# Delta mixer: the 4x4 diagonal blocks inverted in closed form, and the engine orders around them redone

## The chip, the cores and the metric

The kernel runs on one NeuronCore of a Trainium2 chip. The metric is the device time of one execution in microseconds (us), the median of three runs for the kernel before.

## What is computed

The program is a small two-layer network on 4096 tokens of 128 channels: six encoder layers, a mixture of experts, a delta-rule mixer with filters and a gate, and a second mixture. Only the delta rule is changed. Cut to what matters (16 sequences of 256 tokens, 4 heads of 32 channels, chunks of 32 tokens):

```python
def _delta_rule_chunkwise(q, k, v, beta, chunk=32):
    q, k = _l2norm(q), _l2norm(k)
    v, kb = v * beta[..., None], k * beta[..., None]
    M = where(strict_lower, kb_chunk @ k_chunk.T, 0.0)      # 32x32 of each chunk and head
    T = solve_triangular(eye + M, eye, lower=True, unit_diagonal=True)   # (I + M)^-1
    u, w = T @ v_chunk, T @ kb_chunk
    def step(S, xs):                                         # over the chunks, in order
        attn = where(incl_lower, q_i @ k_i.T, 0.0)
        u_adj = u_i - w_i @ S
        return S + k_i.T @ u_adj, q_i @ S + attn @ u_adj
```

## The kernel before

Tokens go through the mixer (`delta_mixer`) in groups of 512, two sequences side by side, with 8 chunks each. So a group has NQ = 16 pairs of sequence and chunk, and with 4 heads 64 matrices of 32x32; a tile such as `MT`, `CT`, `X`, `T` (128 x 16 x 32) holds them all, head h on partitions 32h to 32h+31. There are 8 groups. Everything is written out without a loop: each engine has a function `iteration(j)`, called for j = 0 to 11, in which four groups are at different stages:

- **a** (j): the input is turned, projected to q, k, v and beta, and convolved (`turn_input`, `queries`, `keys`, `values`, `betas` on TensorE, PE; `padded`, `gated`, `beta`, `squares` on ScalarE, ACT; `convolve`, `turn_qk`, `sums` on VectorE, DVE), and GpSimd (POOL) takes the power -1/2 of the sums (`norms`, tile `rn`);
- **b** (j-1): `normalise`, key products (`key_products`), the mask tiles `CT` on POOL (`coupling`), and the inverse begun;
- **c** (j-2): the inverse finished;
- **d** (j-3): the recurrence over 8 chunks. For each n: PE `solve` (U = X R, line 1556), ACT copies U (`solved`), PE `update` (state, line 1567), ACT copies S (`state`), PE `key_state` (line 1544), DVE subtracts and transposes (`residual`, tiles RT and R), and the next `solve` waits for that. The pieces of a, b and c are put between these as filling.

Each engine takes its instructions strictly in the order of its own `iteration`, so what is written earlier holds up what is written later. The inverse of I + M in the kernel before: M is split by masks into a 2x2 level, a 4x4 level and the far rest. The 2x2 inverse is I - C0 (`first_columns` on DVE, with a transpose into `T`, line 1974); PE multiplies C1 by it (`couple_rows`, line 1479), ACT copies the product to `Z` (line 1784), PE multiplies again (`inverse_rows`, line 1492), DVE subtracts (`rows`). That is the inverse of the 4x4 blocks. Then the far rest: one product (`far_rows`, 1504), and three rounds of squaring and applying (`square_and_apply` twice, 1521; `apply_fourth`, 1533), after which `whole_columns` writes X. A PE function over a group issues 64 matmuls; each is an f32 product, which the trace shows as two passes of a weight load and a matmul. So `couple_rows` and `inverse_rows` are 128 such pairs of instructions each.

Before the loop POOL builds masks for six block sizes, and DVE reduces them.

## Time and profile before

| what | value |
|---|---|
| time, median of 3 runs (lowest to highest) | 2692.67 us (2692.12 to 2693.56) |
| the profiled execution: its own time, its span | 2693.48 us, 2691.7 us |
| mean granted TensorE clock, whole span | 0.932 |
| busy: PE matmul, PE weight load, DVE, ACT, POOL | 2311.8, 1553.6, 1671.2, 1056.9, 989.3 us |
| the mixer in the span | from about 1885 to about 2310 us |

How to read it: the busy times are of the whole program, of which the mixer is about a sixth; its limits have to be read from its own stretch. Matmul ends are modelled, PE busy time is not PE at its peak, and the page's chain of work that ended last covers only the tail of the program.

### The profile page before, as it was taken

Reading aid. Unit: us, or ns where it says so; the run is one execution under the profiler, and the core shown is the slowest. Engines: PE = TensorE matmul, PEld = TensorE weight load, DVE = VectorE, ACT = ScalarE, POOL = GpSimd, SP = SyncE. Lnnn points to the kernel's source line nnn. Section 1 sums busy time; section 2 is a strip of 40 time slices with the busy share of each in tenths; the row PEclk is TensorE's granted clock in tenths of the full one; section 3 lists DMA queues with packets and bytes.
Section 4 is the critical chain, followed back from the end, with each engine's and each line's share of the span. In section 5 each row is a group of like instructions: output and inputs, shape, how many; then the busy total and the mean of one; then the engine's idle time right before and its main releaser. Section 6 shows DMA issues by size and latency. Waiting matters only on the chain. (4 is left out here: it accounts for less than half of the span.)

```text
span 2691.7 us, 70969 instructions
## 1 busy us (share of the span) xinstructions
PE 2311.8 (86%) x30608; PEld 1553.6 (58%) x30608; DVE 1671.2 (62%) x4041; ACT 1056.9 (39%) x1948; POOL 989.3 (37%) x891
## 2 busy tenths in 40 slices
PE   1899999999999999999999599998466766778698
PEld 0566666666666666666666366665255556533365
DVE  2576667666766676677667355555555553278576
ACT  3334333433443344334333233333333332365465
POOL 2145444554445444545454401010312120177211
PEclk9999999999999999999999799999677776789799
DMA  4000000000000000100000000000000000200000
GB/s 146 2 2 2 2 2 2 1 2 2 2 2 2 1 2 2 48 2 2 2 2 2 1 1 1 1 1 1 1 4 4 4 4 4 89 0 0 1 17 17
DMA packets 13798, 25.41 MB, mean 9 GB/s; under 512 B 2224, under 2 KB 10800, under 8 KB 12720
## 3 DMA queue, kind: packets, MB, share of 16 engines
q1 hardware_dynamic: 13488, 20.87, 2.1%
q8 instruction: 244, 4.00, 0.6%
q14 instruction: 66, 0.54, 0.1%
HBM read 18.77 MB, written 2.10 MB: 8 GB/s over the span
## 5 line engine op out<-in xcount | busy, mean ns | idle before, releaser
L768 DVE TENSOR_TENSOR enc_sm<-enc_b_sc,enc_cm 128x2048 f32<-128x2048 f32 x192 | 440.0, 2292 | 269.3 <-PE enc_b_sc L448 268.9
L678 ACT ACTIVATE enc_hid<-enc_b_b,wts_cols 128x512 f32<-128x512 f32 x192 | 132.0, 687 | 292.6 <-PE enc_b_b L578 292.6
L463 PE MATMUL enc_b_o<-enc_sm,enc_vx 128*32 128x128 f32 x6144 | 225.2, 275 | 19.4 <-DVE enc_sm L768 19.4
L463 PEld LDWEIGHTS enc_b_o<-enc_sm,enc_vx 128*32 128x32 f32 x6144 | 159.5, 109 | 109.3 <-issue 107.7
L448 PE MATMUL enc_b_sc<-enc_qx,enc_kf 32*128 32x256 f32 x3072 | 220.0, 400 | 0.0
L589 PE MATMUL enc_b_a<-wts_mats,enc_hid 128*128 128x128 f32 x1536 | 213.1, 282 | 0.0
L589 PEld LDWEIGHTS enc_b_a<-wts_mats,enc_hid 128*128 128x128 f32 x1536 | 187.5, 192 | 41.0 <-issue 25.6
L578 PE MATMUL enc_b_b<-enc_h1T,wts_mats 128*128 128x512 f32 x384 | 205.7, 618 | 3.0 <-ACT enc_h1T L717 1.6
L448 PEld LDWEIGHTS enc_b_sc<-enc_qx,enc_kf 32*128 32x128 f32 x3072 | 138.7, 184 | 91.0 <-issue 86.6
L1208 DVE TENSOR_TENSOR moe_hid<-moe_b_v,moe_act 128x512 f32<-128x512 f32 x128 | 88.4, 691 | 147.2 <-ACT moe_act L1128 147.2
L373 POOL TENSOR_TENSOR enc_ksq<-enc_k 128x512 f32<-128x512 f32 x48 | 50.0, 1042 | 312.1 <-ACT enc_k L692 312.1
L1093 PEld LDWEIGHTS moe_b_y<-wts_mats,moe_hid 128*128 128x128 f32 x1024 | 133.0, 192 | 53.6 <-issue 52.7
L1128 ACT ACTIVATE moe_act<-moe_b_g 128x512 f32<-128x512 f32 x128 | 76.5, 597 | 219.0 <-PE moe_b_v L1083 218.9
L841 DVE TENSOR_SCALAR enc_y<-enc_h,enc_mv,enc_rstd 128x128 f32<-128x128 f32 x192 | 158.5, 885 | 1.1 <-POOL enc_rstd L385 1.1
L380 POOL TENSOR_SCALAR enc_h<-enc_h,enc_mv,enc_rstd 128x128 f32<-128x128 f32 x192 | 150.5, 798 | 5.0
L1223 DVE SCALAR_TENSOR_TENSOR moe_acc<-moe_b_y,moe_rw,moe_acc 128x128 f32<-128x128 f32 x480 | 134.8, 344 | 25.3 <-PE moe_b_y L1093 24.0
L674 ACT ACTIVATE enc_osb<-enc_b_o,enc_epsb 128x256 f32<-128x256 f32 x192 | 91.2, 475 | 119.3 <-PE enc_b_o L468 67.8
L823 DVE TENSOR_TENSOR enc_h<-enc_b_a,enc_h 128x512 f32<-128x512 f32 x48 | 33.2, 692 | 167.0 <-PE enc_b_a L589 159.8
L1093 PE MATMUL moe_b_y<-wts_mats,moe_hid 128*128 128x128 f32 x1024 | 135.2, 275 | 0.0
L377 POOL TENSOR_TENSOR enc_rstd<-enc_veps,enc_mhalf 128x4 f32<-128x4 f32 x48 | 48.9, 1019 | 229.2 <-DVE enc_veps L834 229.2
L1083 PE MATMUL moe_b_g<-moe_xT,wts_mats 128*128 128x512 f32 x256 | 132.1, 598 | 0.8 <-ACT moe_xT L1118 0.8
L1083 PE MATMUL moe_b_v<-moe_xT,wts_mats 128*128 128x512 f32 x256 | 131.5, 595 | 0.0
(340 smaller groups left out, 5186.7 us busy)
## 6 DMA issues: line engine op xcount, KB each, us to landing
wts_mats<-in_enc_mats SPq DMA_DIRECT2D x6, 768.0 KB, 11.2
fir_tz<-in_dlt_long SPq DMA_DIRECT2D x4, 1024.0 KB, 9.0
wts_rows<-in_enc_rows SPq DMA_DIRECT2D x6, 448.0 KB, 11.9
top_resid<-in_x SPq DMA_DIRECT2D x8, 256.0 KB, 4.9
wts_mats<-in_moe_up SPq DMA_DIRECT2D x1, 2048.0 KB, 7.9
out_y<-moe_row SPq DMA_DIRECT2D x8, 256.0 KB, 2.3
wts_mats<-in_moe_down SPq DMA_DIRECT2D x1, 1024.0 KB, 10.0
late_up<-in_moe_up SPq DMA_DIRECT2D x1, 576.0 KB, 10.6
```

The lines of the kernel that those rows point to most:

```text
L380: pool.tensor_scalar(h2[:, t, :], h2[:, t, :], mv[:, 1, t, 0:1], rstd[:, 1, t:t + 1], ALU.subtract, ALU.mult).then_inc(y2_step, 1)
L448: ins = pe.matmul(b_sc[:, r, 256 * f:256 * f + 256], kf[rows_r, b, f, t * P:(t + 1) * P], qx[rows_r, b, f, :, t * P:(t + 1) * P], start=Tr ...
L463: ins = pe.matmul(where[r], vx[:, b, t, 8 * f + 2 * r + par, :], sm[:, t % 2, r, 2 * f + par, :], start=(f == 0 and par == 0), stop=(par = ...
L578: pe.matmul(b_b[:, :], mats[:, layer(it), C_W1 + f * P:C_W1 + (f + 1) * P], h1T[:, :], start=True, stop=True).then_inc(hid_done, 1)
L589: ins = pe.matmul(b_a[:, t * D:(t + 1) * D], hid[:, f, t * P:(t + 1) * P], mats[:, layer(it), C_W2 + f * D:C_W2 + (f + 1) * D], start=(f = ...
L674: act.activation(osb[:, t % 2, :], b_o[:, 0:2 * P], ACT.Identity, bias=epsb[:, :]).then_inc(o_ready, 1)
L678: act.activation(hid[:, f, :], b_b[:, :], ACT.Relu, bias=cols[:, layer(it), K_BF1 + f:K_BF1 + f + 1]).then_inc(hid_ready, 1)
L768: dve.tensor_tensor(sm[:, t % 2, :, :, :], b_sc[:, :, :].rearrange("p r (j i) -> p r j i", j=4), cm[:, :].unsqueeze(1).unsqueeze(1).to_bro ...
L841: ins = dve.tensor_scalar(y1[:, t, :], h[:, t, :], mv[:, 0, t, 0:1], rstd[:, 0, t:t + 1], ALU.subtract, ALU.mult)
L1083: last = pe.matmul((b_v, b_g)[i][n % 2][:, :], up[:, e, i, f, :], xT[:, g % 2, :], start=True, stop=True)
L1093: last = pe.matmul(b_y[ge % 2][:, t * D:(t + 1) * D], hid[:, n % 3, t * P:(t + 1) * P], down[:, e, f, :], start=(f == 0 and t == 0), stop= ...
L1223: dve.scalar_tensor_tensor(out=acc[:, g % 2, t, :], in0=y, scalar=wt, in1=acc[:, g % 2, t, :], op0=ALU.mult, op1=ALU.add).then_inc(acc_ste ...
```

## The change

The 4x4 blocks are inverted without PE products of 32x32. All lower entries of the 4x4 blocks of every chunk are first gathered into a tile `near` of 128 x 16 x 4 (`near_blocks`, a sum over the 8 blocks of a row), two matmuls with fixed 0/1 matrices bring the next row's and the row after the next's entries to each partition (`spread_rows`), five small DVE operations apply the closed form, and one multiplication by the block mask spreads the result to 128x512 (`near_inverse`), straight into `GX`. `couple_rows`, `inverse_rows`, `coupled`, `first_columns` and `rows` go; one of three mask products on POOL goes.

The orders change too. `far_rows` moves from stage c to stage b. On PE the squarings come one or two steps earlier, `attend` pieces later. On DVE `near_inverse` stands ahead of `residual(g_d, 6)`, `turn_far` is first, and the last two taps of the short filter stand behind `sums`, after `residual(g_d, 7)`. On ACT the first `squared` stands ahead of state 2, `squares` ahead of state 7. In the setup POOL builds three mask sizes in place of six and two permutation matrices, for which PE waits before its first instruction.

```diff
@@ setup, POOL
-            for l in range(LEVELS + 1):
-                size, count = 2 ** l, P >> l
+            for i, size in enumerate((1, BL, CH)):
...
+            step(pool.memset(next_row[:, :], 0.0))
+            step(pool.memset(third_row[:, :], 0.0))
+            pool.affine_select(out=even, in_=even, compare_op=ALU.not_equal, fill=1.0, base=-1,
+                               pattern=[[-2, P // 2]], channel_multiplier=1).then_inc(shifts, 1)
+            pool.affine_select(out=pair, in_=pair, compare_op=ALU.not_equal, fill=1.0, base=-2,
+                               pattern=[[-BL, P // BL], [0, 2]], channel_multiplier=1).then_inc(shifts, 1)
@@ PE
+            def spread_rows(g):
+                pe.wait_ge(near_ready, g + 1)
...
+                flat = near[:, :, :].rearrange("p c j -> p (c j)")
+                pe.matmul(b_x[:, 0:NQ * BL], next_row[:, :], flat, start=True, stop=True)
+                pe.matmul(b_x[:, NQ * BL:2 * NQ * BL], third_row[:, :], flat, start=True, stop=True).then_inc(spread_done, 1)
-            def couple_rows(g, q):
-            def inverse_rows(g, q):
...
             pe.wait_ge(bw_ready, 1)
+            pe.wait_ge(shifts, 2)
@@ ACT
-            def coupled(g):
-                act.wait_ge(z_done, g + 1)
-                act.activation(Z[:, :, :].rearrange("p c n -> p (c n)"), b_z[:, :], ACT.Copy).then_inc(z_ready, 1)
@@ DVE
-            def first_columns(g):
+            def near_blocks(g):
+                dve.wait_ge(ct_ready[0], g + 1)
+                dve.tensor_reduce(near[:, :, :], CT[:, 0, :, :].rearrange("p c (b j) -> p c j b", j=BL), AX.X, ALU.add
+                                  ).then_inc(near_ready, 1)
+            def near_inverse(g):
+                dve.wait_ge(spread_done, g + 1)
...
+                dve.tensor_tensor(step4[:, :, 0:2], next_near[:, :, 2:4], near[:, :, 1:2].to_broadcast([P, NQ, 2]), ALU.mult
+                dve.tensor_tensor(near[:, :, 2:4], near[:, :, 2:4], step4[:, :, 0:2], ALU.subtract).then_inc(inv4_step, 1)
+                dve.tensor_tensor(step4[:, :, 2], third_near[:, :, 3], near[:, :, 2], ALU.mult).then_inc(inv4_step, 1)
+                dve.tensor_tensor(near[:, :, 3], near[:, :, 3], step4[:, :, 2], ALU.subtract).then_inc(inv4_step, 1)
+                dve.tensor_tensor(inv4[:, :, :], eye4[:, :].unsqueeze(1).to_broadcast([P, NQ, BL]), near[:, :, :], ALU.subtract
+                dve.tensor_tensor(GX[:, 1, :, :].rearrange("p c (b j) -> p c b j", j=BL),
+                                  inv4[:, :, :].unsqueeze(2).to_broadcast([P, NQ, CH // BL, BL]),
+                                  same[:, 0::BL].unsqueeze(1).unsqueeze(3).to_broadcast([P, NQ, CH // BL, BL]), ALU.mult
+                                  ).then_inc(x1_ready, 1)
+                dve.transpose(T[:, :, :].rearrange("p c n -> p (c n)"), GX[:, 1, :, :].rearrange("p c n -> p (c n)")
-            def rows(g):
@@ DVE iteration, its end
                 if in_d:
                     residual(g_d, 7)
                 if in_c:
-                    whole_columns(g_c)
                     residual(g_c, 0)
                 if in_a:
                     sums(g_a)
+                if in_b:
+                    short_filter(g_b, (3, 4))
+                if in_a:
                     convolve(g_a, 2, (0, 1, 2), pad_v, conv_v)
```

How the orders change at the two places that matter. First PE, from chunk 6 of the recurrence to the start of the next iteration, where all four stages run. Before (1492 is `inverse_rows`, 1604 and 1617 `turn_values` and `turn_short`, 1579 `attend`, 1430 `turn_input`; 1556, 1567, 1544 are solve, update, key_state; 1533 `apply_fourth`):

```order
L1567 MATMUL dlt_c<-dlt_U,dlt_kn 32x32 x8
L1533 MATMUL dlt_y<-dlt_GX,dlt_Fb 32x32 x32
L1544 MATMUL dlt_o<-dlt_kbq,dlt_S 32x64 x8
L1533 MATMUL dlt_y<-dlt_GX,dlt_Fb 32x32 x32
L1556 MATMUL dlt_c<-dlt_R,dlt_X 32x32 x8
L1604 MATMUL dlt_k<-top_ident,dlt_vpad 128x128 x4
L1617 MATMUL dlt_k<-top_ident,dlt_sf 128x128 x4
L1579 MATMUL dlt_o<-dlt_AT,dlt_U 32x32 x16
L1492 MATMUL dlt_y<-dlt_Z,dlt_X 32x32 x64
L1556 MATMUL dlt_c<-dlt_R,dlt_X 32x32 x8
L1430 MATMUL dlt_x<-top_ident,top_x 128x128 x4
```

The same place in the changed kernel (1565, 1542, 1554 are update, key_state, solve; 1501 is `far_rows`, 1615 `turn_short`, 1577 `attend`, 1442 `turn_input`):

```order
L1565 MATMUL dlt_c<-dlt_U,dlt_kn 32x32 x8
L1501 MATMUL dlt_z<-dlt_T,dlt_CT 32x32 x32
L1542 MATMUL dlt_o<-dlt_kbq,dlt_S 32x64 x8
L1501 MATMUL dlt_z<-dlt_T,dlt_CT 32x32 x32
L1554 MATMUL dlt_c<-dlt_R,dlt_X 32x32 x8
L1615 MATMUL dlt_k<-top_ident,dlt_sf 128x128 x4
L1577 MATMUL dlt_o<-dlt_AT,dlt_U 32x32 x16
L1554 MATMUL dlt_c<-dlt_R,dlt_X 32x32 x8
L1442 MATMUL dlt_x<-top_ident,top_x 128x128 x4
```

The 64 matmuls of `inverse_rows` are gone from between `attend` and the next iteration's first solve, `far_rows` has taken the place of `apply_fourth`, and `turn_short` follows directly on the last solve.

Second DVE, around the 4x4 blocks. Before (1996 and 2003 apply the second squaring, 1971 and 1974 are `first_columns`, 1920 the short filter, 2020 and 2024 `residual`, 1926 `turn_qk`):

```order
L1996 TENSOR_TENSOR dlt_GX<-dlt_GX,dlt_z 128x256
L2003 STREAM_TRANSPOSE dlt_Fb<-dlt_GX 128x512
L1914 SCALAR_TENSOR_TENSOR dlt_conv<-dlt_pad,top_taps,dlt_conv 128x512 x2
L1971 TENSOR_TENSOR dlt_X<-dlt_eye,dlt_CT 128x512
L1974 STREAM_TRANSPOSE dlt_T<-dlt_X 128x512
L1920 SCALAR_TENSOR_TENSOR dlt_sf<-dlt_vpad,top_ftaps,dlt_sf 128x512 x2
L2020 TENSOR_TENSOR dlt_RT<-dlt_vbT,dlt_o 128x32 x2
L2024 STREAM_TRANSPOSE dlt_R<-dlt_RT 128x64
L1926 STREAM_TRANSPOSE dlt_qk_tq<-dlt_conv 128x1024
```

In the changed kernel (2016 is `whole_columns`, 1973 to 1990 `near_inverse`, 2027 and 2031 the residual of chunk 6, 1921 `turn_qk`):

```order
L2016 TENSOR_TENSOR dlt_X<-dlt_GX,dlt_y 128x512
L1973 TENSOR_TENSOR dlt_step<-dlt_x,dlt_near 128x16x2
L1976 TENSOR_TENSOR dlt_near<-dlt_near,dlt_step 128x16x2
L1978 TENSOR_TENSOR dlt_step<-dlt_x,dlt_near 128x16
L1980 TENSOR_TENSOR dlt_near<-dlt_near,dlt_step 128x16
L1982 TENSOR_TENSOR dlt_inv<-dlt_eye,dlt_near 128x64
L1985 TENSOR_TENSOR dlt_GX<-dlt_inv,dlt_same 128x512
L1990 STREAM_TRANSPOSE dlt_T<-dlt_GX 128x512
L2027 TENSOR_TENSOR dlt_RT<-dlt_vbT,dlt_o 128x32 x2
L2031 STREAM_TRANSPOSE dlt_R<-dlt_RT 128x64
L1921 STREAM_TRANSPOSE dlt_qk_tq<-dlt_conv 128x1024
```

Seven operations and `whole_columns` now stand directly ahead of the residual for which the recurrence waits.

## Rows read from the trace of the kernel before

**Rows 1.** Timeline: start us, us, engine, line, count [idle before, releaser]; solves and one residual.

```profile
2112.32 0.24 DVE L2024 STREAM_TRANSPOSE dlt_R<-dlt_RT 128x64 f32<-128x64 f32 x1
2118.58 0.33 PE L1556 MATMUL dlt_c<-dlt_R,dlt_X 32*32 32x32 f32 x16
2125.01 0.44 PE L1556 MATMUL dlt_c<-dlt_R,dlt_X 32*32 32x32 f32 x16 [1.71 <-DVE dlt_R L2024]
...
2141.94 0.37 PE L1556 MATMUL dlt_c<-dlt_R,dlt_X 32*32 32x32 f32 x16 [0.69 <-DVE dlt_R L2024]
...
2153.46 0.43 PE L1556 MATMUL dlt_c<-dlt_R,dlt_X 32*32 32x32 f32 x16
2157.55 0.43 PE L1556 MATMUL dlt_c<-dlt_R,dlt_X 32*32 32x32 f32 x15
2163.24 0.33 PE L1556 MATMUL dlt_c<-dlt_R,dlt_X 32*32 32x32 f32 x16
...
2284.51 0.44 PE L1556 MATMUL dlt_c<-dlt_R,dlt_X 32*32 32x32 f32 x16
```

**Rows 2.** One stretch of 43 us by engine: busy, count; last PEclk, DMA, GB/s.

```profile
2102.00:2145.00 43.00, 30.14 (x1302) 22.99 (x1295) 25.88 (x56) 14.86 (x40) 9.57 (x4) 0.77 0.02 4
```

**Rows 3.** DMA queues from 1975 to 2260 us: packets, MB, share.

```profile
q8 instruction: 70, 1.15, 1.6%
```

**Rows 4.** Timeline of PE, two neighbouring gaps.

```profile
2131.18 0.54 PE L1465 MATMUL dlt_k<-dlt_kbq,dlt_kT 32*32 32x64 f32 x24 [1.32 <-issue]
...
2135.03 0.70 PE L1521 MATMUL dlt_y<-dlt_GX,dlt_Fb 32*32 32x64 f32 x24 [1.88 <-issue]
```

**Rows 5.** Timeline, a longer gap of PE and the DVE operation ahead of it.

```profile
2105.99 0.71 DVE L1974 STREAM_TRANSPOSE dlt_T<-dlt_X 128x512 f32<-128x512 f32 x1
2106.81 0.71 PE L1479 MATMUL dlt_z<-dlt_T,dlt_CT 32*32 32x32 f32 x62 [3.03 <-issue]
```

**Rows 6.** Groups by line, 1975 to 2260 us: busy us, mean ns, idle before.

```profile
L1492 PE MATMUL dlt_y<-dlt_Z,dlt_X 32*32 32x32 f32 x896 | 12.9, 220 | 3.6 <-issue 3.6
L1479 PE MATMUL dlt_z<-dlt_T,dlt_CT 32*32 32x32 f32 x801 | 11.7, 208 | 23.0 <-issue 18.7 <-DVE dlt_T L1974 4.3
```

**Rows 7.** Timeline, POOL's power and the residual of chunk 1.

```profile
2117.29 5.86 POOL L1410 TENSOR_TENSOR dlt_rn<-dlt_ss,dlt_mhalf 128x32 f32<-128x32 f32 x1 [26.47 <-DVE dlt_ss L1934]
...
2124.39 0.28 DVE L2020 TENSOR_TENSOR dlt_RT<-dlt_vbT,dlt_o 128x32 f32<-128x32 f32 x2
```

**Rows 8.** Timeline, sums, short filter and the transposes of the filtered values.

```profile
2106.63 1.50 DVE L1920 SCALAR_TENSOR_TENSOR dlt_sf<-dlt_vpad,top_ftaps,dlt_sf 128x512 f32<-128x512 f32 x2
2115.77 1.22 DVE L1931 TENSOR_REDUCE dlt_ss<-dlt_sq 128x32 f32<-128x1024 f32 x1 [2.07 <-ACT dlt_sq L1764]
2115.37 1.06 PE L1617 MATMUL dlt_k<-top_ident,dlt_sf 128*128 128x128 f32 x4
```

**Rows 9.** Timeline of PE, one half of a squaring.

```profile
2135.92 1.94 PE L1521 MATMUL dlt_z<-dlt_GX,dlt_Fb 32*32 32x64 f32 x64
```

**Rows 10.** DVE: a group of 128x512 operations, and a small one of the setup.

```profile
L2009 DVE TENSOR_TENSOR dlt_X<-dlt_GX,dlt_y 128x512 f32<-128x512 f32 x7 | 4.8, 688 | 3.0 <-PE dlt_y L1533 3.0
1910.13 0.18 DVE L2104 TENSOR_TENSOR dlt_couple<-dlt_compact 128x32 f32<-128x32 f32 x1
```

**Rows 11.** Timeline, the start of the mixer and its masks.

```profile
1885.88 1.09 PE L1430 MATMUL dlt_x<-top_ident,top_x 128*128 128x128 f32 x4 [8.57 <-POOL dlt_bw L1374]
1887.36 1.14 POOL L1391 TENSOR_SCALAR_AFFINE_SELECT dlt_full<-dlt_ones 128x128 f32<-128x128 f32 x1
1904.49 0.36 DVE L2092 TENSOR_REDUCE dlt_eye<-dlt_full 128x32 f32<-128x128 f32 x1
1910.40 5.43 POOL L1410 TENSOR_TENSOR dlt_rn<-dlt_ss,dlt_mhalf 128x32 f32<-128x32 f32 x1 [1.97 <-DVE dlt_couple L2104]
```

**Rows 12.** Timeline, the power of the next two groups.

```profile
1942.59 5.87 POOL L1410 TENSOR_TENSOR dlt_rn<-dlt_ss,dlt_mhalf 128x32 f32<-128x32 f32 x1 [14.16 <-DVE dlt_ss L1934]
...
1981.52 5.86 POOL L1410 TENSOR_TENSOR dlt_rn<-dlt_ss,dlt_mhalf 128x32 f32<-128x32 f32 x1 [19.78 <-DVE dlt_ss L1934]
```

More of the change, by code:

```diff
@@ L1654, in iteration @@
                     solve(g_d, 2)
+                if in_a:
+                    keys(g_a)
+                if in_d:
+                    update(g_d, 2)
+                if in_c:
+                    square_and_apply(g_c, 0, 2, p3_done)
+                if in_d:
+                    key_state(g_d, 3)
+                if in_c:
+                    square_and_apply(g_c, 1, 2, p3_done)
+                if in_d:
+                    solve(g_d, 3)
                     for m in range(0, 2):
@@ L1658, in iteration @@
                 if in_d:
[L1659 to L1671 removed]
                     update(g_d, 3)
[L1673 removed]
+                    for m in range(2, 3):
                         attend(g_d, m)
                     key_state(g_d, 4)
[L1676 removed]
                 if in_a:
@@ L1680, in iteration @@
                 if in_d:
+                    solve(g_d, 4)
+                    for m in range(3, 4):
+                        attend(g_d, m)
+                if in_d:
                     update(g_d, 4)
                 if in_c:
-                    square_and_apply(g_c, 0, 2, p3_done)
+                    apply_fourth(g_c, 0)
                 if in_d:
@@ L1686, in iteration @@
                 if in_c:
-                    square_and_apply(g_c, 1, 2, p3_done)
+                    apply_fourth(g_c, 1)
                 if in_d:
                     solve(g_d, 5)
+                if in_b:
+                    spread_rows(g_b)
+                if in_d:
+                    for m in range(4, 5):
+                        attend(g_d, m)
+                if in_d:
+                    update(g_d, 5)
                 if in_a:
@@ L1693, in iteration @@
                 if in_d:
-                    update(g_d, 5)
-                if in_b:
-                    couple_rows(g_b, 0)
-                if in_d:
                     key_state(g_d, 6)
                 if in_b:
-                    couple_rows(g_b, 1)
+                    turn_values(g_b)
                 if in_d:
                     solve(g_d, 6)
-                    for m in range(4, 6):
+                    for m in range(5, 6):
                         attend(g_d, m)
@@ L1890, in iteration @@
                 if in_d:
+                    state(g_d, 6)
+                    solved(g_d, 6)
+                if in_a:
+                    beta(g_a)
+                    squares(g_a)
+                if in_d:
+                    state(g_d, 7)
                     solved(g_d, 7)
-                if in_a:
-                    squares(g_a)
                 if in_b:
+                    far(g_b)
                     keep_values(g_b)
@@ L2029, in iteration @@
                 if in_c:
-                    rows(g_c)
+                    turn_far(g_c)
                 if in_b:
@@ L2064, in iteration @@
                 if in_c:
-                    applied(g_c, ALU.add, p3_done, sq4_ready, w2_ready)
-                    turn_square(g_c, p3_done, sq4_ready, f4_ready)
-                if in_a:
-                    convolve(g_a, 1, (1, 2), pad_k, conv_k)
+                    whole_columns(g_c)
                 if in_b:
-                    first_columns(g_b)
-                    short_filter(g_b, (3, 4))
+                    near_inverse(g_b)
                 if in_d:
@@ new lines, in _ @@
+            dve.tensor_tensor(tmp[:, 2, :], full[:, 2, :], upper[:, 1, :], ALU.mult).then_inc(masks2, 1)
+            dve.wait_ge(masks2, 3)
+            for dst, src in ((couple[:, 0, :], tmp[:, 0, :]), (strict[:, :], tmp[:, 1, :]), (causal[:, :], tmp[:, 2, :]),
+                             (eye[:, :], full[:, 0, :]), (same[:, :], full[:, 1, :])):
+                dve.tensor_reduce(dst, src.rearrange("p (h i) -> p i h", h=HD), AX.X, ALU.add).then_inc(const_ready, 1)
+            dve.wait_ge(const_ready, 5)
```

248 lines of the change are left out of this document (103 added, 145 removed).

## The prediction

> **What bounds the mixer now.** I read the windows view of the mixer first, then the timeline of one full iteration (all four stages a to d at work), then the groups of lines and the DMA queues of that stretch. The iteration is measured from first solve to first solve, 2118.58 to 2163.24: 44.7 us [rows 1]. In such a stretch no engine is full: PE is busy 30.1 of 43 us, DVE 25.9, and PE's granted clock is 0.77 on average [rows 2], so it moves between its levels of 1.2 and 2.4 GHz. What sets the pace is the recurrence (solve, copy, update, copy, key_state, subtraction, transposition, eight times) with filling between its steps, and two things stretch it.
>
> The first is the instruction stream. In 285 us, 6.4 iterations, 70 blocks of instructions arrive by DMA, 1.15 MB, so 16.4 KB each and 11 for an iteration [rows 3]. An iteration of PE before has about 1400 pairs of a weight load and a matmul; 11 blocks for 1400 pairs is 128 pairs a block. In the timeline PE stops inside runs of equal matmuls, where nothing can be waited for, and between the gaps at 2131.18 and 2135.03 lie 24+16+32+16+40 = 128 pairs, so 3.85 us for one block with gaps of 1.32 and 1.88 us at its ends [rows 4]. I take these gaps as PE waiting for its own instructions. By the same spacing 11 blocks need 11 x 3.85 = 42 of the 44.7 us.
>
> The second is queue order. PE's gap of 3.03 us before `couple_rows` is booked as issue, but T ends on DVE at 2106.70 and PE begins at 2106.81 [rows 5]: PE waits for DVE, which has two convolution taps ahead of `first_columns`.
>
> The Trainium skill (Runtime: NRT & Kernel Launch, Instruction fetch mechanics) says the opposite of my first point: fetching is hidden, since instructions are dispatched more slowly than they arrive. The gaps of [rows 4] speak against it here; what it would make of the change is a rival below.
>
> **The change in a full iteration.** Gone on PE are 2 x 128 pairs, 18% of the stream. Their execution is 12.9/7 = 1.8 us and 11.7/6.3 = 1.9 us [rows 6], and with them go two of eleven blocks. `far_rows` only moves. The two new products are 4 pairs of passes, some 0.3 us. I follow the recurrence from the residual of chunk 7 round to it, with the durations of the trace.
>
> *Residual 7 to solve 1.* Before: the residual ends at 2112.56 and solve 1 starts at 2125.01, 12.45 us, because `sums` starts late (2115.77, after 2.07 us of waiting for squares [rows 8]), POOL then takes 5.86 us [rows 7], and chunk 1's residual stands behind `normalise` on DVE. After: squares come before state 7, so `sums` follows at once: 0.24 + 1.4 us, POOL 5.86, `normalise` 2 x 0.69, residual 0.55, in all 9.6 us on DVE's side. On PE `turn_short` now waits for the short filter behind `sums`: 0.24 + 1.4 + 1.5 = 3.2 us [rows 8], a new wait of about 2.9 us that before is none. Behind it: `turn_short` 1.06 [rows 8], attends 0.65, solve 0.44, two transposition blocks 1.3, update 0.44, key_state 0.65 and two halves of a squaring, 1.94 each at the low clock [rows 9]: 3.3 + 8.4 = 11.7 us, at the high clock about 9. The slower of the two sides is 9.6 to 11.7; I take 11.0: **-1.5** (-2.8 to -0.7).
>
> *Solve 1 to solve 4*, 16.9 us before [rows 1]: 32 pairs of attends leave, `turn_far` is no longer ahead of the key transposes (0.7 us), but state 4 now stands behind the second `squared` on ACT, which waits for DVE's `applied` behind `attention` (+0.9). **-1.3** (-3 to +0.5).
>
> *Solve 4 to solve 6*, 11.5 us before [rows 1]: the 3.03 us gap goes, and so do the two halves of `couple_rows`. In their place residual 6 stands behind `whole_columns` 0.69 [rows 10], the seven operations and 0.55 of its own. Five small ones at 0.18 [rows 10] with a handover of 0.05 each are 1.15, the spread 0.69 and the transpose 0.71 [rows 5, 10]: 3.25 us + 0.55, and solve 6 at 4.2 us after solve 5, or 4.8 with a late spread. The sum over a 128x512 tile, `near_blocks`, is half of the 1.22 us of [rows 8] and stands ahead of a convolution. **-2.3** (-4 to 0).
>
> *Solve 6 to solve 7*, 4.1 us before [rows 1]: state 7 stands behind `beta` and `squares` on ACT, and squares wait for the 1.25 us transpose `turn_qk` on DVE; state 7 comes some 3.2 us after residual 6 in place of 1.9, and 128 pairs of `far_rows` fill. 5.2 us: **+1.1** (+0.5 to +2).
>
> Sum -4.0 us an iteration, to 40.7 us (9 blocks would allow 9 x 3.85 = 34.7). Five such iterations: **-20** (ends -40 and +9; the parts share their causes, and 8.1 us, two blocks of 4.06 each, is the most a shorter stream gives).
>
> **Start.** PE begins at 1885.88 once `bw` is there [rows 11]; now it waits until POOL has built everything. From 1887.36, where POOL's first mask starts, stand six mask operations, two memsets and two more selects; the first of them takes 1.14, the later ones less [rows 11]. Between 5 and 8 us; I take 5.6, so PE begins at 1893: +7.0. DVE's reduction of the masks runs from 1904.49 to 1910.31 before POOL's power starts at 1910.40 [rows 10, 11]; three products and five reductions of 0.3 to 0.36 and one difference are 3.0 in place of 5.8: -2.8. **+4.2** (+3 to +6).
>
> **Filling up.** From power to power it is 32.2 us (1910.40 to 1942.59) and 38.9 (to 1981.52) [rows 11, 12]; there `couple_rows`, its copy on ACT (ahead of `gated`) and `inverse_rows` (ahead of the next `turn_input`) lie in the path. Following DVE's new queue from one power to the next gives 26 to 27 for the first; for the second I take 34. **-11** (-4 to -15).
>
> **Running out.** 2163.24 to 2284.51 holds the last full iteration and the two with stages b to d and c to d [rows 1]. The first of the two loses the same 256 pairs and, without stage a, has less new waiting: -5. The other loses `far_rows`, 128 pairs: -2.5. **-7.5** (-3 to -12). The last, 25 us of bare recurrence, stays. Nothing behind the mixer changes.
>
> Sum: +4.2 - 20 - 11 - 7.5 = -34.3. Against the profiled execution's 2693.48 that is 2659.2; its time lies 0.8 above the median of the runs, so **2658 us**.
>
> **Rivals.**
> A. *The instruction stream is the whole bound.* For it: 42 of 44.7 us by the spacing of [rows 4]. Against: gaps booked to DVE's R and T [rows 1, 5]. Then each of the 16 blocks saved (8 groups x 256 pairs) gives 3.5 to 4.06 us, 56 to 65, less 4.2: 2632 to 2641.
> B. *The stream is hidden*, and the gaps inside runs have another cause that stays. Then what goes is execution, 3.7 us, and the 3.03 us wait, and the new waits (2.9 at `turn_short`, 1.9 beyond the old step at residual 6, 0.9 at state 7) cost 5.7: 1.0 us gained in each of six iterations, 6 in filling up, 4.2 lost at the start: 2685. This is the Trainium skill's rule named above, as this kernel would show it.
> C. *Slower: `near_inverse` on the recurrence.* The removed products covered waits that remain, so that their 3.7 us are not saved, while the 5.7 us are paid in full: 5.7 - 3.03 = +2.7 in each of seven iterations and +4.2, so 2716. It decides when a full iteration takes over 46 us; DVE, with 25.9 of 43 us busy [rows 2], has room, which speaks against it.
> D. *Nothing to see*: gains of B on two iterations alone, 2690 to 2696.
>
> **Numbers.** Forecast (2642 to 2676) 0.62, A 0.15, B 0.13, C 0.04, D 0.06. The range reaches into half of A and a part of B: 2636 to 2681. A measurement of this kernel can tell about 0.2%, 5.4 us. Faster by more than that: forecast, A and most of B, 0.88; same: the rest of B and D, 0.07; slower 0.05.
>
> **What would show it.** Iterations of 40 to 42 us from first solve to first solve; nine blocks of instructions in each, and gaps inside runs fewer but of the same 1 to 2 us; PE waiting for the short filter before `turn_short`; no 3 us wait before the 32x32 products after update 5, but solve 6 waiting for R; PE's first instruction of the mixer 6 to 8 us later. I am wrong if the iterations stay above 44 us, if the gaps grow as the runs get denser, or if the spread and its seven DVE operations take well over 3.3 us.

## The result, and the profile after

The changed kernel takes 2633.11 us, median of 4 runs (2630.99 to 2636.27), against 2692.39 of the kernel before beside it: ratio 0.9782, 95% interval 0.9765 to 0.9799. It is faster by 59 us where 34 were forecast, and below the forecast's range. Its profiled execution took 2636.27 us, 57.2 less than the one of before; its span is 2634.4 us.

Each of these rows is a stretch of five full groups from first solve to first solve, in the windows view (busy us and count of PE, PE's weight loads, DVE, ACT, POOL; then the granted clock). Before:

```profile
1984.10:2210.00 225.90, 159.98 (x7010) 125.97 (x7003) 131.95 (x290) 81.56 (x209) 47.15 (x21) 0.74 0.02 4
```

After:

```profile
1976.50:2165.60 189.10, 140.09 (x5735) 103.35 (x5738) 142.43 (x312) 77.05 (x203) 46.47 (x16) 0.81 0.02 4
```

45.2 us a group became 37.8. Of these 7.4 us, 4.0 are PE's busy time, for 255 records of products less in each group, and 3.4 its idle time. DVE works more than before (142 against 132 us) in less time.

The timeline of one full group after, read as [rows 1], [rows 4], [rows 8], [rows 10] and [rows 11]:

```profile
1897.63 1.09 PE L1442 MATMUL dlt_x<-top_ident,top_x 128*128 128x128 f32 x4 [15.46 <-POOL dlt_third_row L1405]
...
2047.85 0.25 DVE L2031 STREAM_TRANSPOSE dlt_R<-dlt_RT 128x64 f32<-128x64 f32 x1
...
2051.03 1.12 PE L1615 MATMUL dlt_k<-top_ident,dlt_sf 128*128 128x128 f32 x4 [2.08 <-DVE dlt_sf L1915]
...
2052.53 0.42 PE L1554 MATMUL dlt_c<-dlt_R,dlt_X 32*32 32x32 f32 x16
...
2056.08 1.06 PE L1519 MATMUL dlt_z<-dlt_GX,dlt_Fb 32*32 32x64 f32 x64
...
2057.33 0.31 PE L1554 MATMUL dlt_c<-dlt_R,dlt_X 32*32 32x32 f32 x11 [0.19 <-DVE dlt_R L2031]
...
2065.27 0.35 PE L1519 MATMUL dlt_y<-dlt_GX,dlt_Fb 32*32 32x64 f32 x10 [0.60 <-issue]
...
2068.74 0.28 PE L1577 MATMUL dlt_o<-dlt_AT,dlt_U 32*32 32x32 f32 x10 [1.63 <-issue]
...
2070.48 1.02 DVE L1966 TENSOR_REDUCE dlt_near<-dlt_CT 128x64 f32<-128x512 f32 x1
...
2070.91 0.33 PE L1554 MATMUL dlt_c<-dlt_R,dlt_X 32*32 32x32 f32 x16
...
2077.11 0.19 DVE L1973 TENSOR_TENSOR dlt_step<-dlt_x,dlt_near 128x32 f32<-128x32 f32 x1 [2.61 <-PE dlt_x L1489]
...
2081.22 0.44 PE L1554 MATMUL dlt_c<-dlt_R,dlt_X 32*32 32x32 f32 x16
...
2089.80 0.42 PE L1554 MATMUL dlt_c<-dlt_R,dlt_X 32*32 32x32 f32 x16
```

The gaps inside runs of equal products are still there, and still 128 pairs of weight load and matmul apart: from 2065.27 to 2068.74 PE issues 128 of them in 3.47 us. `turn_short` waits for the short filter; the 3.03 us wait of [rows 5] is gone. The whole mixer, from POOL's copy into `bw` to the first operation of the next stage, fell from 425.4 to 364.4 us.

### The profile page after: what moved, and what is told of

It is laid out like the page before. It is cut to its first block and busy times, and to the rows that moved or that the text cites. A ratio compares the mean times of both kernels' runs of the same rounds, so it can differ in the third digit from the quotient of the medians.

```text
span 2634.4 us, 66940 instructions
## 1 busy us (share of the span) xinstructions
PE 2286.0 (87%) x28592; PEld 1519.6 (58%) x28592; DVE 1678.0 (64%) x4066; ACT 1050.1 (40%) x1940; POOL 980.0 (37%) x881
## 5 line engine op out<-in xcount | busy, mean ns | idle before, releaser
L589 PEld LDWEIGHTS enc_b_a<-wts_mats,enc_hid 128*128 128x128 f32 x1536 | 187.5, 192 | 41.2 <-issue 25.7
```

Source lines behind the costliest of these rows:

```text
L589: ins = pe.matmul(b_a[:, t * D:(t + 1) * D], hid[:, f, t * P:(t + 1) * P], mats[:, layer(it), C_W2 + f * D:C_W2 + (f + 1) * D], start=(f = ...
```

## The experiments

One table first. "Before there" is the median of the kernel before on the chip of that row. "Mixer" is the stretch just named. "Group" is a quarter of the time from the fourth of the eight powers of `norms` on POOL to the eighth, in which every group is a full one; "clock" is the granted clock there. Both are of the profiled execution. "Blocks" is what PE's instructions of a group make, at 128 pairs of weight load and matmul each. The ratio is to the kernel before on the same chip, from the runs beside each other; it can differ a little from the quotient of the medians.

The kernel before takes 2692 to 2708 us (medians) by chip, and its single executions there lie between 2687 and 2713. So medians of rows with different "before there" can't be set against each other to less than some 16 us. The only trace of the kernel before, the first row, is of an execution of 2693 us, faster than most beside the experiments. Outside the mixer all 18 traces take between 2265 and 2275 us. So a part of what the other chips take longer must be in the mixer, and 425.4 and 45.9 us are low for them: differences to the first row in the columns "mixer" and "group" are low ends. Differences of a group under about 1 us say little, as the four groups of one trace differ among themselves by 0.8 to 6 us.

| kernel | orders | blocks | median us | before there | ratio (95%) | mixer us | group us | clock |
|---|---|---|---|---|---|---|---|---|
| before | old | 11 | 2692.4 | 2692.4 | 1 | 425.4 | 45.9 | 0.75 |
| changed | new | 9 | 2633.1 | 2692.4 | 0.978 (0.977 to 0.980) | 364.4 | 37.8 | 0.82 |
| b_dense1 | old | 9 | 2672.8 | 2708.5 | 0.987 (0.985 to 0.990) | 402.6 | 43.8 | 0.79 |
| b_dense2 | old | 9 | 2679.9 | 2708.5 | 0.991 (0.988 to 0.993) | 403.8 | 43.4 | 0.84 |
| a_far3 | new | 11 | 2685.8 | 2708.5 | 0.993 (0.990 to 0.995) | 411.1 | 44.6 | 0.77 |
| a_dense | new | 9 | 2633.3 | 2708.5 | 0.972 (0.970 to 0.975) | 361.9 | 37.8 | 0.89 |
| closed_old | old | 9 | 2672.9 | 2696.3 | 0.990 (0.986 to 0.994) | 403.8 | 44.8 | 0.69 |
| b_Tearly | old | 11 | 2685.6 | 2696.3 | 0.996 (0.994 to 0.998) | 416.6 | 44.7 | 0.77 |
| a_shifts | new | 9 | 2629.9 | 2696.3 | 0.973 (0.970 to 0.977) | 358.3 | 37.7 | 0.81 |
| a_short | new | 9 | 2641.8 | 2696.3 | 0.979 (0.975 to 0.983) | 370.4 | 38.1 | 0.80 |
| a_less | new | 8 | 2624.4 | 2698.8 | 0.972 (0.968 to 0.976) | 353.6 | 36.5 | 0.83 |
| closed_less | old | 8 | 2676.0 | 2698.8 | 0.991 (0.987 to 0.994) | 405.7 | 45.5 | 0.70 |
| a_dve_old | new but filter | 9 | 2639.0 | 2698.8 | 0.978 (0.974 to 0.981) | 369.4 | 37.6 | 0.82 |
| closed_dve | old but filter | 9 | 2664.2 | 2698.8 | 0.988 (0.984 to 0.991) | 390.4 | 42.7 | 0.76 |
| a_far_old | new but shift | 9 | 2649.5 | 2701.8 | 0.981 (0.978 to 0.984) | 382.6 | 41.4 | 0.77 |
| a_fill_old | new but PE fillers | 9 | 2662.7 | 2701.8 | 0.987 (0.984 to 0.989) | 387.4 | 42.8 | 0.75 |
| closed_dense | old | 9 | 2687.3 | 2701.8 | 0.996 (0.994 to 0.997) | 417.2 | 47.4 | 0.71 |
| a_best | new | 9 | 2633.5 | 2701.8 | 0.976 (0.973 to 0.979) | 358.5 | 37.5 | 0.81 |

### Is it the number of instructions or their execution?

**b_dense1** and **b_dense2** (the loop runs once and twice; the same edit for `b_y` and `Z`):

```diff
-                        ins = pe.matmul(b_z[quad(h), c * CH:(c + 1) * CH], CT[quad(h), 1, c, :], T[quad(h), g % 2, c, :],
-                                        start=True, stop=True)
+                for m in range(1):
+                    ins = pe.matmul(b_z[:, q * SEQ:(q + 1) * SEQ], ident[:, :],
+                                    T[:, g % 2, q * NSTEP:(q + 1) * NSTEP, :].rearrange("p c n -> p (c n)"),
+                                    start=True, stop=True)
```

> The kernel before, with the 64 products of couple_rows and the 64 of inverse_rows of a group replaced by 4 full 128x256 products with the identity (they copy T to b_z and Z to b_y, so the inverse inside a chunk is left out and the output is another). The same engines wait for the same things in the same order. PE's execution stays about what it was (the 256 records of the two steps took 1.8 and 2.0 us a group, the full products should take 1.3 to 1.9 us each), but PE issues 248 pairs of weight load and matmul fewer in a group. Theory 1, the arrival of PE's instructions paces the loop (a block of 128 pairs each 3.5 to 4.1 us): 1.94 blocks fewer in each of 8 groups, 45 to 62 us less, 2630 to 2647 us. Theory 2, what counts is the time in which PE executes: within 6 us of the kernel before. Theory 3, the gain came from the new orders and the wait for T (3.03 us a group): within 6 us of the kernel before, too, since neither is touched.

> As b_dense1, with each of the 4 full products issued twice (8 a group): PE's execution in the two steps is now about twice what it was before (some 3 us a group more than b_dense1), with only 8 pairs a group more. Theory 1: within 8 us of b_dense1, so still 40 to 60 us under the kernel before. Theory 2: 15 to 30 us above b_dense1, and 15 to 30 us above the kernel before.

Measured: 36 us under the kernel before by the medians, less than theory 1's 45 to 62, far more than the 6 of theories 2 and 3. Twice the execution cost 7 us of median and, in the traces, 1.2 us of mixer. So what was removed counted by its number, not by its execution. It bought four fifths of what theory 1 gave it at the least: 36 us, spread over eight groups 4.5 each. The traces have 2.1 for a full group, against the low 45.9 of the first row.

**a_far3** and **a_dense**, the same question asked of the changed kernel (`for m in range(3):` around the loop of `far_rows`; for a_dense two of the full products above ahead of each half):

> The changed kernel, with the 64 products of far_rows in a group issued three times over (the same result written again, nothing left out): 256 pairs more in each group, the number that the change took away. Theory 1: two blocks more in each of 8 groups at 3.5 to 4.1 us, 50 to 66 us more, 2683 to 2699 us. Theory 2: the added execution alone, 2 x 1.85 us a group, less what falls into waits: 15 to 30 us more, 2648 to 2663 us. Theory 3 (orders): the same as theory 2 or less, and the kernel still ahead of the kernel before.

> The changed kernel, with 4 full 128x256 products with the identity added to far_rows in a group (written to b_z and then overwritten, nothing left out): 3 to 4 us more of PE execution a group, as in a_far3, but only 8 pairs more. Theory 1: well under half of a_far3's rise, 0 to 20 us more, 2633 to 2653 us. Theory 2: the same rise as a_far3, 15 to 30 us.

Measured: 53 us over the changed kernel's median for 256 pairs a group, 0 for the same execution in 8 pairs; and these two runs, on one chip, are 53 us apart too. Theory 1 holds here with its number: 6.8 us a group for two blocks. The full products raised the clock from 0.82 to 0.89, and the group stayed at 37.8 us. The timeline of PE in a_far3 shows a block bare:

```profile
2107.50 0.67 PE L1502 MATMUL dlt_z<-dlt_T,dlt_CT 32*32 32x32 f32 x56 [2.37 <-issue]
...
2111.26 1.93 PE L1502 MATMUL dlt_z<-dlt_T,dlt_CT 32*32 32x32 f32 x128 [2.36 <-issue]
...
2115.02 0.37 PE L1502 MATMUL dlt_z<-dlt_T,dlt_CT 32*32 32x32 f32 x9 [1.83 <-issue]
```

Exactly 128 products of one line, with nothing to wait for, stand between two gaps; they execute in 1.93 us and come round every 3.76. In the waits of PE over the four groups the extra pairs show as idle time at their own line (us in total, times, longest), where the changed kernel has 2.9 us:

```profile
PE dlt_z L1502 <- issue: 23.3, 12, 2.6
```

What the gaps are can be read from the packets of the instruction queue (q8, 16.4 KB each), whose starts and ends the traces hold. One such packet of the changed kernel ends at 2067.40 us, and PE goes on at 2068.74. In its four groups all 27 idle times of PE that are booked as issue, 24.8 of 39.8 us of idle time, end 1.2 to 1.6 us after the end of a packet, and none of the 20 booked to another engine does. In a_far3 it is all 35, 49.3 of 52.2 us. In the kernel before it is 23 of 25, 32.6 of 54.5 us; the other two, and by [rows 5] also one of the 23, are the waits of 3.03 us for T. So PE waits in these gaps for its own instructions. In no trace do two packets start less than 3.2 us apart.

The four runs on this chip also price the two halves of the change, beside 2708.5 us of the kernel before: two blocks fewer alone (b_dense1) 36 us, the new orders alone (a_far3) 23 us, both (a_dense) 75 us. Each is worth something alone, and together they are worth 16 us more than the sum of 59.

### Is it the orders?

**closed_old** has the changed kernel's instructions in the old queues:

```diff
 PE, ahead of update 6
-                if in_b:
-                    couple_rows(g_b, 1)
...
+                if in_b:
+                    spread_rows(g_b)
 DVE
                 if in_c:
-                    rows(g_c)
+                    widen(g_c)
...
-                    first_columns(g_b)
+                    near_blocks(g_b)
...
                     sums(g_a)
+                if in_b:
+                    near_inverse(g_b)
```

> The changed kernel's closed form in the orders of the kernel before: near_blocks where first_columns stood, spread_rows behind solve 6 in the place of couple_rows, the five small operations behind sums, the spread over the blocks and its transpose where rows stood, far_rows at the start of the next iteration; PE, ACT and DVE otherwise in the order of before, and the wait for the shift masks moved to their first use. Instructions as in the changed kernel. Theory 1: most of the gain is there, 45 to 60 us under the kernel before (2633 to 2648 us). Theory 3 (the new orders carry the gain): at most half of it, 10 to 30 us under the kernel before. Theory 2: the removed execution, 3.8 us a group less the added 1.3, some 20 us.

Measured: 23 us of median under the kernel before beside it, and 22 us of mixer. That is inside the 10 to 30 of theory 3 and near the 20 of theory 2; theory 1's 45 to 60 fell here, as the other two had fallen with a_far3. So none of the three holds for all runs. Most of the mixer's gain lies outside the full groups, which take 44.8 us, 1.1 under the trace of before; some of it is the start, as this kernel waits for the shift masks only at their first use (first power 21.6 us after `bw`, for 25.0 in the kernel before and 27.4 in the changed kernel). So do closed_less, closed_dve, closed_dense, a_far_old and a_fill_old. By the groups of the traces two blocks fewer are worth 1.1 (closed_old) to 2.1 us (b_dense1) in the old orders and 6.8 in the new ones, the new orders with 11 blocks 1.3, and both 8.2; measured against the low first row, the first three are low ends. I formed theory 4: a group takes the longer of two times, the arrival of its instructions and the chain of waits that the orders set.

> The changed kernel, with the 64 products of apply_fourth in a group replaced by 2 full 128x256 products with the identity (the last power of the inverse is left out of the result): 124 pairs fewer a group, about one block of 128, so that 8 blocks are left of 9. Theory 4, formed after the first eight runs: the time of a group is the larger of two bounds, the arrival of instructions (blocks of 128 pairs) and the chain of waits that the orders set, and by the new orders the arrival is still the larger. Then a group takes some 3.5 to 4.2 us less: 25 to 34 us under the changed kernel. If the chain of the new orders is as long as the arrival: within 10 us of it.

> The same replacement in closed_old (the closed form in the old orders; the last power of the inverse is left out of the result): 8 blocks a group. Theory 4: in the old orders the chain of waits, some 44 us a group, is the larger bound, so that one block fewer brings little: 0 to 10 us under closed_old. Theory 1 alone: 25 to 34 us under it.

In both `apply_fourth` becomes two full products:

```diff
-                        ins = pe.matmul(b_y[quad(h), c * CH:(c + 1) * CH], Fb[quad(h), c, :], GX[quad(h), 1, c, :],
-                                        start=True, stop=True)
+                ins = pe.matmul(b_y[:, q * SEQ:(q + 1) * SEQ], ident[:, :],
+                                Fb[:, q * NSTEP:(q + 1) * NSTEP, :].rearrange("p c n -> p (c n)"),
+                                start=True, stop=True)
```

closed_less has the ratio of closed_old, 0.991 for 0.990, and a group 0.7 us longer: in these orders a block fewer brings nothing, as theory 4 said. a_less took 9 us less than the changed kernel by the medians, 17 by the ratios, and 1.3 us a group, not the 3.5 to 4.2 of an arrival-bound group: theory 4's 25 to 34 us were missed. If theory 4 is right, the new orders have a chain of their own of about 36 us, just under the arrival of 9 blocks; no run shows that chain by itself. PE's waits in the four full groups say what the chains are. closed_old:

```profile
PE dlt_c L1556 <- DVE dlt_R L2027: 13.6, 13, 2.8
PE dlt_c L1556 <- issue: 8.5, 8, 2.0
PE dlt_o L1544 <- ACT dlt_S L1799: 8.3, 8, 1.3
PE dlt_z L1503 <- issue: 5.9, 4, 2.2
PE dlt_x L1442 <- DVE dlt_inv L1976: 4.9, 4, 1.2
```

The changed kernel:

```profile
PE dlt_k L1615 <- DVE dlt_sf L1915: 7.2, 4, 2.1
PE dlt_o L1577 <- issue: 6.8, 4, 1.9
PE dlt_c L1554 <- issue: 6.4, 6, 1.8
PE dlt_o L1542 <- ACT dlt_S L1805: 5.8, 8, 1.3
PE dlt_y L1531 <- issue: 5.6, 5, 2.3
...
PE dlt_c L1554 <- DVE dlt_R L2031: 0.5, 2, 0.3
```

Two of closed_old's waits come from where its new pieces stand: 4.9 us at `turn_input` for the small operations behind `sums`, and the 5.9 us at `far_rows` (1503). These are booked as issue, but follow no packet; at 2156.23 PE begins 0.10 us after DVE's transpose into T has ended. In all 2.7 us a group, so closed_old is not the old orders alone; the kernel before has waits for T of its own in its four groups, three of 3.03 us and one of 2.50.

Waiting for residuals (`R`) fell from 13.6 to 0.5 us with the same instructions. More than half of the 7.1 us a group between the two is not waiting: PE's busy time is 31.5 us a group against 27.8, at a granted clock of 0.69 against 0.82. The windows view of the four groups, closed_old:

```profile
2017.50:2196.88 179.38, 126.03 (x4592) 97.57 (x4592) 107.85 (x249) 63.72 (x165) 31.67 (x12) 0.69 0.02 3
```

The changed kernel:

```profile
2011.72:2162.73 151.01, 111.17 (x4592) 82.54 (x4592) 113.07 (x249) 62.01 (x165) 36.97 (x13) 0.82 0.02 4
```

### Which part of the orders?

**a_far_old** undoes the stage shift alone, **a_fill_old** the places of PE's other products, with one copy on ACT. In brief:

```diff
 a_far_old, PE: stage c starts with far_rows again
-                    square_and_apply(g_c, 0, 1, p2_done)
+                    far_rows(g_c, 0)
...
-                    square_and_apply(g_c, 0, 2, p3_done)
+                    square_and_apply(g_c, 0, 1, p2_done)
...
-                    far_rows(g_b, 0)
+                    apply_fourth(g_c, 0)
 a_fill_old, PE: keys, values, betas and attend a step or so away
                     solve(g_d, 2)
-                if in_a:
-                    keys(g_a)
+                    for m in range(0, 2):
+                        attend(g_d, m)
...
                     solve(g_d, 3)
+                if in_a:
+                    keys(g_a)
...
+                    solve(g_d, 4)
                 if in_a:
                     values(g_a)
-                if in_d:
-                    solve(g_d, 4)
```

> The changed kernel with the stage shift alone undone: far_rows at the start of the next iteration again, the two squares and apply_fourth one step later each, on ACT and DVE too; everything else (convolutions, short filter, keys, values, betas, spread_rows, attend) in its new place, the spread over the blocks and its transpose behind sums. The shift masks are waited for at their first use. Same instructions, 9 blocks a group. Theory 4a, the shift is what shortened the chain: 42 to 45 us a group, 35 to 55 us over the changed kernel. Theory 4b, the places of the fillers are: under 40 us a group, 0 to 15 us over it. Theory 4c, both count: 40 to 42 us a group.

> The changed kernel with the stage shift kept and only PE's fillers back where the old orders had them: keys behind solve 3, the attend products in pairs behind solves 2 and 6 and ahead of key_state 4, values behind solve 4, betas behind solve 5, spread_rows behind update 5, turn_values beside turn_short; on ACT only the copy of the keys goes along, behind solve 3's. The shift masks are waited for at their first use. Theory 4a: within 10 us of the changed kernel, 37 to 39 us a group. Theory 4b: 41 to 45 us a group, 25 to 55 us over the changed kernel.

Measured: 41.4 and 42.8 us a group. The first is what theory 4c gave, neither 4a nor 4b; the second lies in 4b's range, which 4c shares. So both count: each, undone alone, gives back half or more of the way to closed_old's 44.8, and they do not add. Against the kernel before beside them (2701.8 us) a_far_old is still 52 us faster and a_fill_old 39. The waits show two different chains. In a_far_old PE sits at `turn_short`:

```profile
PE dlt_k L1617 <- DVE dlt_sf L1918: 18.7, 4, 4.8
```

`whole_columns`, which stage c now ends with, stands ahead of `sums` and the filter on DVE, and it waits for the last product; the spread and its transpose, which I had to put behind `sums` since stage c holds `GX` until then, add 1.4 us to that, so a part of the 3.6 us is of my making. In a_fill_old PE waits for the residuals and states of the recurrence, whose copies stand behind others:

```profile
PE dlt_c L1556 <- DVE dlt_R L2025: 14.0, 9, 2.8
PE dlt_o L1544 <- ACT dlt_S L1799: 12.1, 12, 2.0
```

**closed_dve** and **a_dve_old** move single DVE fillers in each order:

```diff
 closed_dve
                     near_blocks(g_b)
-                    short_filter(g_b, (3, 4))
                 if in_d:
                     residual(g_d, 6)
+                if in_b:
+                    short_filter(g_b, (3, 4))
 a_dve_old
+                if in_b:
+                    short_filter(g_b, (1, 2))
                 if in_d:
                     residual(g_d, 5)
...
                     near_inverse(g_b)
+                    short_filter(g_b, (3, 4))
                 if in_d:
                     residual(g_d, 6)
...
-                if in_b:
-                    short_filter(g_b, (1, 2))
...
-                if in_b:
-                    short_filter(g_b, (3, 4))
```

> closed_old, with only taps 3 and 4 of the short filter (1.54 us) moved on DVE from ahead of residual 6 to behind it: solve 6 there waited 2.78 us for its residual. If that wait costs what it lasts: 1.2 to 1.5 us a group, 8 to 12 us under closed_old. Theory 1 alone: 0 to 3 us.

> The changed kernel, with only the two parts of the short filter put back on DVE where the old orders had them: taps 1 and 2 ahead of residual 5, taps 3 and 4 ahead of residual 6. Theory 4, with the place of DVE's fillers as what lengthens the chain: solve 5 and solve 6 wait for their residuals, 3 us a group and 15 to 30 us over the changed kernel. Theory 1 alone (instructions the same): within 5 us of it, and perhaps under it, since turn_short's wait of 1.77 us goes.

closed_dve: 9 us of median under closed_old, 6 by the ratios, whose intervals overlap, so that the times alone do not settle it; the traces have 13 us less of mixer and 2.1 us less a group for one pair of operations of 1.54 us. That is what was expected where a wait costs what it lasts. Both parts of the filter put back in the new orders changed nothing in the full groups (37.6): PE's wait for `R` rose from 0.5 to 18.2 us over four groups, and the wait for the filter and part of the gaps went in exchange. Its median is 6 us higher, its ratio the same; the trace has 6 us more in filling up (127.2 us from the start to the fourth power, against 121.4). So my 15 to 30 us for it was wrong. The reading that fits is that a wait of PE costs nothing where the next block would have kept it waiting anyway.

**b_Tearly** moves `first_columns` ahead of `convolve(g_a, 1, (1, 2), ...)` in the kernel before; **a_short** puts the last taps of the short filter directly behind residual 7:

```diff
                 if in_d:
                     residual(g_d, 7)
+                if in_b:
+                    short_filter(g_b, (3, 4))
                 if in_c:
                     residual(g_c, 0)
                 if in_a:
                     sums(g_a)
-                if in_b:
-                    short_filter(g_b, (3, 4))
```

> The kernel before, with first_columns moved ahead of the last two taps of the k convolution on DVE, so that T is there some 1.5 us earlier and couple_rows should wait about 1.5 us for it and not 3.03. Theory 1: the wait gave PE's instructions time to arrive, so most of what it loses comes back in gaps: 0 to 5 us under the kernel before. Theory 3 (a wait costs what it lasts): 1.5 us in each of 8 groups, 10 to 13 us under it.

> The changed kernel, with the last two taps of the short filter put behind residual 7 on DVE, ahead of the next group's first residual and of sums, so that turn_short no longer waits 1.77 us for them. Theory 1: the wait lets instructions arrive, its end brings 0 to 5 us. Theory 3: 1.77 us in each of 8 groups, 10 to 14 us under the changed kernel; it could be lost again if the first residual, now two taps later, comes too late for the next solve.

b_Tearly: ratio 0.996, 11 us, for 1.5 us of a wait in each of 8 groups, as theory 3 had it. So in the kernel before that wait was on the path. a_short: no gain. PE's wait for the filter fell to 1.7 us in four groups, and the wait for `R` rose from 0.5:

```profile
PE dlt_c L1554 <- DVE dlt_R L2031: 12.7, 9, 2.3
```

`sums`, put behind the filter, starts POOL's power later, and residual 1 stands behind `normalise`. Its median is 12 us above a_shifts on the same chip, about half of it the start. So this run moved a wait and does not tell what one costs.

### The clock, and the start

**closed_dense**, closed_old with a_dense's full products:

> closed_old with 4 full 128x256 products with the identity added to far_rows in a group, as a_dense adds them to the changed kernel (nothing left out, 3 to 4 us more of execution a group). In closed_old the granted clock was 0.69 in the full groups and PE's products took 31.5 us a group, against 0.82 and 27.8 in the changed kernel. Theory 5, the lower clock is what holds the old orders: the added products raise the clock (in a_dense 0.82 to 0.89) and the time falls, 0 to 15 us under closed_old. Theory 4, the chain of waits: the products stand on the path at the group's start and add 2 to 4 us a group, 10 to 30 us over closed_old.

It took 14 us more, 2.6 us a group, and the clock rose only to 0.71: theory 4's 10 to 30, and not theory 5. Together with a_dense (0.82 to 0.89, same time) and b_dense2 (0.79 to 0.84, 0.4 us less a group in the trace but 7 us more of median) no run shows a higher clock making the kernel faster. But none raised the clock of closed_old without new work on its path, so what share of the 3.7 us of busy time is cause and what follows from the waiting stays open.

**a_shifts** and **a_best**:

```diff
 a_shifts, PE
-            pe.wait_ge(shifts, 2)
             for j in range(ngroups + 4):
...
 spread_rows
+                if g == 0:
+                    pe.wait_ge(shifts, 2)
                 flat = near[:, :, :].rearrange("p c j -> p (c j)")
 a_best, PE, besides
-                if in_b:
-                    turn_short(g_b)
                 if in_d:
                     for m in range(6, 8):
                         attend(g_d, m)
+                if in_b:
+                    turn_short(g_b)
```

> The changed kernel, with PE's wait for the two shift masks moved from the start of the mixer to the first spread_rows, its first use of them. PE's first instruction should come some 6.9 us earlier. By the chain of before it is not the whole of it: DVE's masks now stand next in line; 3 to 7 us under the changed kernel if nothing else holds the start, 0 if POOL's masks hold DVE as long.

> a_shifts, with PE's last two attends ahead of turn_short, so that they fill 0.65 us of its wait of 1.77 us for the short filter. If the wait costs what it lasts: 0.5 us a group, 3 to 6 us under a_shifts, so 2624 to 2627 us. If the arrival of instructions is the bound: within 3 us of a_shifts. It could lose a few us where the copies of turn_short on ACT come later, ahead of the group's output.

a_shifts: the mixer takes 358.3 us for 364.4, the first power comes 20.5 us after `bw` for 27.4, PE's first product 0.44 us after it (timeline):

```profile
1896.07 1.09 PE L1442 MATMUL dlt_x<-top_ident,top_x 128*128 128x128 f32 x4 [8.56 <-POOL dlt_bw L1380]
```

Its median is 3 us lower than the changed kernel's and its ratio 0.973 against 0.978, with intervals that touch. It beats the kernel before plainly; that it beats the changed kernel is shown by the trace of its start, not by the times. a_best is no better than it: the mixer takes 358.5 us and the ratio is 0.976.

## Why the prediction was off, point by point

**The start**, forecast +4.2: +2.5 measured (27.4 us from `bw` to the first power for 25.0). PE began 7.3 us after `bw` for 0.4, as forecast.

**Filling up**, -11: -14.8. The powers lie 25.7 and 30.6 us apart, for 32.2 and 38.9 [rows 12]; the first just below the 26 to 27 forecast, the second 3.4 below its 34.

**Running out**, -7.5: -11.8, above all the iteration without stage a (35.3 us for 44.4).

**Five full iterations**, -20: -36.8, which is inside the ends given and is two thirds of the error. This is the term that failed: -4.0 us for a full iteration, where 7.4 were measured over the five. In the group shown above, against [rows 1]: residual 7 to solve 1 9.2 us for 12.45 (-3.2, forecast -1.5); solve 1 to solve 4 13.6 for 16.9 (-3.3, forecast -1.3); solve 4 to solve 6 10.3 for 11.5 (-1.2, forecast -2.3); solve 6 to solve 7 4.8 for 4.1 (+0.7, forecast +1.1). In the first I took 1.94 us for a half of a squaring [rows 9], and it took 1.06, so DVE's 9.6 us, well estimated, set the end and not PE's 11.7. The windows view gives a granted clock of 0.50 for the 1.94 us of before and of 1.00 for the squaring after. The second holds no removed work at all, and I priced it by the few things that moved; it gained the most. Those few (attends of 0.65 us away, -0.7, +0.9) add up to about -0.45, so that even the -1.3 is not worked out. The windows view of it, before and after:

```profile
2125.01:2141.94 16.93, 12.15 (x469) 8.97 (x469) 8.69 (x23) 5.16 (x15) 3.71 (x3) 0.80 0.02 4
2057.33:2070.91 13.58, 10.24 (x454) 7.15 (x454) 11.69 (x26) 6.35 (x18) 3.43 (x2) 1.00 0.02 5
```

PE is busy 1.9 us less, at a granted clock of 1.00 for 0.80 and with 15 records fewer, and idle 1.4 us less: the waits inside it for `R` and the state were 1.5 us and are 0.2, while the gaps booked as issue stayed, 3.2 and 3.1 us. The prediction had no term for the clock here and none for these waits.

The method was at fault more than a figure. I priced each segment by the waits in it and gave the shorter stream only its removed execution and one gap. The runs show the two halves helping each other: on one chip 36 us for two blocks fewer, 23 for the orders, and 75 for both. Theory 4 explains it by two bounds of nearly equal length, 11 blocks at 3.5 to 4.1 us and the old orders' chain of about 44 us; a sum over parts cannot show such a thing. It is too simple as it stands, since a_less gained less than it says and each half gained more; that no chain was measured by itself is its open end. I had 42 us of blocks in a 44.7 us iteration before me, and no estimate of the chain as a whole.

**Rival A**, the instruction stream as the whole bound, gave the right time, 2632 to 2641, partly by luck: its evidence, gaps 128 pairs apart, was sound, and with the new orders two blocks are worth nearly its price (53 us), but in the old orders fewer instructions buy 36 us and not its 56 to 65. **Rival B**, a hidden stream, is refuted by a_far3 against a_dense and by the packets that end the gaps. The Trainium skill (Runtime: NRT & Kernel Launch, Instruction fetch mechanics) states the rule behind B, that fetching is hidden. With 128 of these 32x32 products to a block and 1.93 us for their execution, against 3.2 us and more from packet to packet, the trace differs. **Rival C** had the new waits right in kind: `turn_short` waits 1.8 us on average (2.9 forecast), the small operations of `near_inverse` follow each other at 0.22 us (0.23 forecast). But it counted them as paid in full; in the changed kernel the same wait filled, moved or lengthened (a_best, a_short, a_dve_old) did not change a full group by more than 0.4 us. `near_blocks` took 1.02 us, not 0.61, without any effect on the total that I can see.

Not settled: the clock's share, above; how long the chain of each order is by itself; and which of the other moves on DVE and ACT matter, as only the stage shift, PE's fillers and the short filter were tried alone.

## What to carry to other kernels

Where PE issues many tiny products, count instructions: here no 128 pairs of weight load and matmul came in less than 3.2 us, however short their execution, and taking away 256 of them a group gave 36 us in one order and 53 in the other. Then work out the second bound as a whole, by following one iteration's chain through the queues, before pricing a change part by part: where the two are close, remove instructions and unblock the queues together, and do not judge one by what it gives without the other. And set a wait for a constant at its first use. Before comparing single traces, look at what the same kernel takes beside each.

## What the hardware showed unexpectedly

PE stops inside runs of equal products at intervals of exactly 128, 3.47 to 3.76 us apart in a_far3, with 1.5 to 2.6 us idle where the products are all 32x32 with 32 columns, and goes on 1.2 to 1.6 us after a packet of its instructions has landed. Full 128x256 products with the identity, four a group, cost nothing at all in the changed kernel (mixer 361.9 us with them, 364.4 without) and raised the granted clock of the stretch from 0.82 to 0.89. A sum from 128x512 to 128x64 with a strided view took DVE 1.02 us, against 0.69 for a multiplication over the same 512 columns.
